# Attention and mixture-of-experts block on one core: ten units of the shared expert ahead of the expert loop instead of eight, laid in by quarters; two instead of four last scatters in one lane; another order of the last sums

**Profiler page.** One profiled execution on the slowest core, in us unless ns is written; L12 is line 12 of the kernel. 1 busy time (PEld: TensorE's weight loads), 2 busy tenths in 40 slices (PEclk: granted clock), 3 DMA queues, 4 the chain that ended last, 5 costly groups with the idle time before them and its releaser, 6 DMA issues.

```text
span 579.8 us, 6266 instructions
## 1 busy us (share of the span) xinstructions
PE 536.4 (93%) x2087; PEld 290.6 (50%) x2087; DVE 245.3 (42%) x641; ACT 161.8 (28%) x342; POOL 224.6 (39%) x221
## 2 busy tenths in 40 slices
PE   4999999678799999999999999999999999999835
PEld 2545545444355555555555555555555555554312
DVE  0786779999612232222222321223222322325535
ACT  3775797673011111211111111111211111120000
POOL 3052155642343354434444444434633363432200
PEclk9999999999999999999999999999999999999969
DMA  8947386789277999989999999999999999868487
GB/s 278 355 167 274 85 290 222 278 300 364 65 271 210 312 280 303 285 261 327 286 278 308 329 299 274 331 277 269 316 300 273 303 308 326 224 121 261 90 298 298
DMA packets 53704, 155.06 MB, mean 267 GB/s; under 512 B 7264, under 2 KB 8800, under 8 KB 52128
## 3 DMA queue, kind: packets, MB, share of 16 engines
q1 hardware_dynamic: 34944, 109.74, 52.3%
q0 software_dynamic: 16320, 40.39, 30.1%
q10 hardware_dynamic: 2400, 4.46, 2.2%
HBM read 116.28 MB, written 38.28 MB: 267 GB/s over the span
## 4 chain that ended last, share of the span: by engine, by line
PE 57%; DMA 18%; DVE 10%; issue 8%; SPq 2%; ACT 2%; POOL 2%; POOLq 0%; DVEq 0%; ACTq 0%
PE bank L870 22%; DMA out<-y,table 12%; PE bank L727 7%; PE bank L738 6%; PE bank L855 4%; PE bank L829 4%; PE bank L640 4%; PE bank L852 3%; PE bank L845 3%; DMA raw_down<-in_sh_down 3%; DMA odd_sum<-y,table 3%; DVE bn L1130 1%; DVE x L1127 1%; PE bank L836 1%; DVE ones_hi L1192 1%
## 5 line engine op out<-in xcount | busy, mean ns | idle before, releaser
L870 PE MATMUL bank<-gu_w,gxT 128*128 128x384 f32 x512 | 178.9, 493 | 2.2 <-ACT gxT L1058 2.2
L870 PEld LDWEIGHTS bank<-gu_w,gxT 128*128 128x128 f32 x512 | 93.2, 190 | 79.8 <-issue 28.9
L563 POOL DMA_INDIRECT out<-y,table x34 | 54.1, 1591 | 199.6 <-DVE y L1360 166.2
L1346 DVE TENSOR_TENSOR hid<-bank,eg 128x192 f32<-128x192 f32 x64 | 22.9, 358 | 178.9 <-ACT eg L1066 178.9
L1066 ACT ACTIVATE eg<-bank 128x192 f32<-128x192 f32 x64 | 21.2, 332 | 275.6 <-PE bank L870 275.6
L727 PE MATMUL bank<-xnT,upT 128*128 128x512 f32 x192 | 86.2, 595 | 1.6 <-ACT sg L973 1.5
L569 POOL DMA_INDIRECT gx<-rows_dram,table x64 | 63.1, 985 | 27.7 <-issue 19.2
L1360 DVE TENSOR_SCALAR y<-bank,gx 128x512 f32<-128x512 f32 x64 | 45.1, 746 | 54.1 <-PE bank L855 54.1
L640 PE MATMUL bank<-w,h1T 128*128 128x512 f32 x128 | 57.7, 593 | 0.0
L738 PE MATMUL bank<-downT,shid 128*128 128x512 f32 x96 | 44.9, 611 | 11.6 <-DVE shid L1232 11.6
L727 PEld LDWEIGHTS bank<-xnT,upT 128*128 128x128 f32 x192 | 34.9, 190 | 39.1 <-issue 36.4
(11 more groups left out here) (179 smaller groups left out, 511.5 us busy)
## 6 DMA issues: line engine op xcount, KB each, us to landing
gu_w<-in_gate_up SPq DMA_DIRECT2D x64, 768.0 KB, 6.8
dn_w<-in_down SPq DMA_DIRECT2D x32, 768.0 KB, 5.4
x<-in_x SPq DMA_DIRECT2D x4, 1024.0 KB, 14.0
feat_dram<-feat SPq DMA_DIRECT2D x16, 256.0 KB, 3.4
out<-shid SPq DMA_DIRECT2D x8, 512.0 KB, 4.1
odd_sum<-shid SPq DMA_DIRECT2D x8, 512.0 KB, 4.9
rows_dram<-rows ACTq DMA_DIRECT2D x4, 1024.0 KB, 10.0
gu_w<-out SPq DMA_DIRECT2D x4, 1024.0 KB, 8.1
```

What stands on the lines that cost most here:

```text
L563: pool.indirect_dma_start(sums[lane(e)], bass.IndirectOffsetOnAxis(ap=table[:, e:e + 1], axis=0), y[:, e % YB, :], None, compute_op=ALU.ad ...
L870: last = nc.tensor.matmul(GU[e % 2][:, 0:2 * I], gxT[:, e % 2, c, :], gu_w[:, e % U, c, :], start=(c == 0), stop=(c == KC - 1))
```

**Timings so far.**

- time, median of 3 runs: 582.22 us (580.47 to 582.86)
- profiled execution, its own time: 581.39 us
- its span: 579.8 us
- TensorE (PE) busy: 536.4 us, 93%
- VectorE (DVE) busy: 245.3 us, 42%
- ScalarE (ACT) busy: 161.8 us, 28%
- GpSimd (POOL) busy: 224.6 us, 39%
- moved by DMA: 155.06 MB, 267 GB/s over the span

**Computes.**

```python
x = x + gat_layers(ctx_512, layernorm(x))           # two graph attention layers
xf = layernorm(x)                                    # input of the experts
...
scores = softmax(xf @ gate_w.T)
topk_w, topk_idx = top_k(scores, 6)
buf_tok, buf_w = slots(topk_idx, topk_w)             # (64, 128): token and weight of each slot
gx = xp[buf_tok]                                     # gather
gu = einsum('ech,ehi->eci', gx, gate_up_proj)
g, u = split(gu, 2)
eo = einsum('eci,eih->ech', silu(g) * u, down_proj) * buf_w[..., None]
routed = zeros.at[buf_tok].add(eo)                   # scatter with add
shared = silu(xf @ shared_gate_w.T) * (xf @ shared_up_w.T) @ shared_down_w.T
return x + routed + shared
```

**Patch.** Units get an order of their own (`seq`): all six up units of batches 0 and 1 come first. Ten units up (before: six up and two down) run ahead of the loop, and they are laid between the other work of TensorE in single chunks (`fill`, 40 chunks in 16 places) rather than as whole units. The waits for a bank follow the new order. ScalarE and VectorE do their parts of these units at other places, the Silu of the first one between two uses of Exp. `LAST` goes from 4 to 2, so that expert 61 scatters into `odd_sum`. After the loop the merges of the second sum and the units up come before the merges of the first sum, and the last batch's rows get the unit down before the last merge; the load of batch 2 of the second sum waits for the last scatter to be sent. The load of `w0` moves from the queue of SyncE to that of ScalarE.

```diff
@@ -41,8 +41,8 @@
 UP2 = U // 2
 GX = 8
 YB = 8
-LAST = 4
-EARLY = 8
+LAST = 2
+EARLY = 10
 LATE = 10
 EXP_FLOOR = -87.336
 SLO = 8
@@ -291,11 +291,19 @@
         turn = {what: at_ for at_, what in enumerate(order)}
-        units = 10
+        ups = [[(b, r) for r in range(2 * SC)] for b in range(B)]
+        downs = [[(b, 2 * SC + t) for t in range(TB)] for b in range(B)]
+        seq = ups[0] + ups[1] + downs[0] + ups[2] + downs[1] + downs[2] + ups[3] + downs[3]
+        total_units = len(seq)
         def first_unit(e):
-            return EARLY + min(e * (units * B - EARLY - LATE) // (E - U - 1), units * B - EARLY - LATE)
+            return EARLY + min(e * (total_units - EARLY - LATE) // (E - U - 1), total_units - EARLY - LATE)
+
+        def bank_before(u):
+
+            mine = [v for v in range(u) if seq[v][1] % 2 == seq[u][1] % 2]
+            return seq[mine[-1]] if mine else None
         sums = [a["out"], nc.dram_tensor("odd_sum", (T, D), F32, kind="Internal").ap()]
@@ -352,10 +360,7 @@
                 def store_last(h):
                     here = slice(h * TB // 2, (h + 1) * TB // 2)
-                    if h == 0:
-                        sp.wait_ge(total_ready, NT - TB // 2)
-                    else:
-                        sp.wait_ge(x3_ready, NT)
+                    sp.wait_ge(total_ready, NT - TB // 2 + h * TB // 2)
                     sp.dma_start(a["out"][(B - 1) * N:B * N, :].rearrange("(p t) d -> p t d", t=TB)[:, here, :],
                                  k.x[:, (B - 1) * TB:B * TB, :][:, here, :]).then_inc(out_stored, 16)
@@ -374,8 +379,6 @@
                                  ).then_inc(dn_in[q % UP2], 16)
                 load_nodes(0)
-                sp.dma_start(w0[:].rearrange("f (h o) -> f h o", h=H),
-                             a["W0"].rearrange("h f o -> f h o")).then_inc(w0_in, 16)
                 sp.dma_start(w1[:].rearrange("p h c o -> p h (c o)"),
                              a["W1"].rearrange("h (p c) o -> p h (c o)", c=KC)).then_inc(w1_in, 16)
                 load_nodes(1)
@@ -419,9 +422,8 @@
                 sp.wait_ge(x3_ready, NT - TB)
                 load_sum(1, 0)
                 load_sum(1, 1)
-                sp.wait_ge(sent, 1)
+                sp.wait_ge(sent, 2)
                 load_sum(1, 2)
-                sp.wait_ge(sent, 2)
                 sp.wait_ge(y_ready, E - YB + TB)
                 sp.wait_ge(added[0], 16 * sum(lane(d) == 0 for d in range(E - YB + TB)))
                 load_sum(1, B - 1)
@@ -714,26 +716,40 @@
                                                 of[:, :, lo_, :], start=(lo_ == 0), stop=(lo_ == SLO - 1))
                     return last
-                def half_up(b, s, g):
-
-                    m = b * SC + s
-                    if s == 0 and b:
-                        pe.wait_ge(x3_ready, b * TB)
-                    elif m:
-                        pe.wait_ge(shid_ready if g else sg_ready, m)
+                def bank_free(u):
+
+                    before = bank_before(u)
+                    if before is None:
+                        pe.wait_ge(l1_exp, NT)
+                    elif before[1] >= 2 * SC:
+                        pe.wait_ge(x3_ready, before[0] * TB + before[1] - 2 * SC + 1)
                     else:
-                        pe.wait_ge(l1_exp, NT)
-                    for c in range(KC):
+                        pe.wait_ge(shid_ready if before[1] % 2 else sg_ready, before[0] * SC + before[1] // 2 + 1)
+
+                def half_up(u, chunks=range(KC)):
+
+                    b, r = seq[u]
+                    s, g = r // 2, r % 2
+                    if 0 in chunks:
+                        bank_free(u)
+                    for c in chunks:
                         last = nc.tensor.matmul(UP[g][:], k.upT[:, c, g * SI + s * P:g * SI + (s + 1) * P],
                                                 xnT[:, c, b * N:(b + 1) * N], start=(c == 0), stop=(c == KC - 1))
-                    last.then_inc(sup_done, 1)
-
-                def shared_down(b, t):
-                    n = b * TB + t
-                    if t >= 2:
-                        pe.wait_ge(x3_ready, n - 1)
-                    else:
-                        pe.wait_ge(shid_ready, b * SC + SC)
+                    if KC - 1 in chunks:
+                        last.then_inc(sup_done, 1)
+
+                def fill(n):
+
+                    for step in range(filled[0], filled[0] + n):
+                        half_up(step // KC, (step % KC,))
+                    filled[0] += n
+
+                filled = [0]
+
+                def shared_down(u):
+                    b, t = seq[u][0], seq[u][1] - 2 * SC
+                    pe.wait_ge(shid_ready, b * SC + SC)
+                    bank_free(u)
                     for s in range(SC):
                         last = nc.tensor.matmul(UP[t % 2][:], shid[b % 2][:, s, t * P:(t + 1) * P], k.downT[:, s, :],
                                                 start=(s == 0), stop=(s == SC - 1))
@@ -741,11 +757,10 @@
                 def unit(u):
-                    b, r = u // units, u % units
-                    if r < 2 * SC:
-                        half_up(b, r // 2, r % 2)
+                    if seq[u][1] < 2 * SC:
+                        half_up(u)
                     else:
-                        shared_down(b, r - 2 * SC)
+                        shared_down(u)
                 pe.wait_ge(consts, 1)
                 nodes_turn(0)
@@ -778,39 +793,51 @@
                         gate(0)
                     if n == 14:
                         turn_logits(0)
-                unit(0)
+                fill(4)
                 xn_turn(6)
                 xn_turn(7)
                 place(0)
+                fill(1)
                 gate(1)
+                fill(1)
                 turn_logits(1)
-                unit(1)
-                for t in range(TB):
-                    xn_turn(2 * TB + t)
+                fill(3)
+                xn_turn(8)
+                xn_turn(9)
+                fill(2)
+                xn_turn(10)
+                xn_turn(11)
                 place(1)
                 gate(2)
+                fill(1)
                 turn_logits(2)
-                unit(2)
+                fill(6)
                 invert(0)
-                for t in range(TB):
-                    xn_turn(3 * TB + t)
+                xn_turn(12)
+                xn_turn(13)
+                fill(1)
+                xn_turn(14)
+                xn_turn(15)
+                fill(1)
                 gate(3)
+                fill(1)
                 turn_logits(3)
                 place(2)
                 invert(1)
+                fill(1)
                 invert_rest()
-                unit(3)
+                fill(4)
                 place(3)
-                unit(4)
+                fill(4)
                 invert(2)
                 pe.wait_ge(cross2_ready, 1)
                 collect(RFIN, cross2, k.pick_z, lambda lo_: lo_).then_inc(spare_done, 1)
-                unit(5)
+                fill(5)
                 invert(3)
+                fill(1)
                 pe.wait_ge(cross_ready, 1)
                 collect(LIST, cross, k.pick_a, lambda lo_: SLO - 1 - lo_).then_inc(fin_done, 1)
-                for u in range(6, EARLY):
-                    unit(u)
+                fill(4)
                 def statistics():
                     pe.wait_ge(stats_ready, 1)
@@ -882,7 +909,7 @@
                 down_first(PAIRS - 1)
                 down_rest(PAIRS - 1)
                 statistics()
-                for u in range(units * B - LATE, units * B):
+                for u in range(total_units - LATE, total_units):
                     unit(u)
             @block.scalar
@@ -972,6 +999,8 @@
                         act.wait_ge(shid_ready, m - 1)
                     nc.scalar.activation(sg[:, m % 2, :], UP[0][:], ACT.Silu).then_inc(sg_ready, 1)
+                act.dma_start(w0[:].rearrange("f (h o) -> f h o", h=H),
+                              a["W0"].rearrange("h f o -> f h o")).then_inc(w0_in, 16)
                 act.dma_start(b0t[:], a["b0"].rearrange("h o -> (h o)").rearrange("(p c) -> p c", c=KC)).then_inc(b0_in, 16)
                 act.dma_start(b1bc[:], a["b1"].rearrange("h o -> (h o)").rearrange("(u d) -> u d", u=1)
                               .broadcast_to([P, H * O])).then_inc(b1_in, 16)
@@ -1020,20 +1049,21 @@
                 copy_logits(1)
                 store_rows(1)
                 gate_exp(0)
+                silu(0, 0)
                 for t in range(TB):
                     norm(2 * TB + t)
                 for t in range(TB):
                     copy_xn(2 * TB + t)
                 gate_exp(1)
+                silu(0, 1)
                 copy_logits(2)
-                silu(0, 0)
                 store_rows(2)
                 for t in range(TB):
                     norm(3 * TB + t)
                 for t in range(TB):
                     copy_xn(3 * TB + t)
```

(44 more changed lines are left out.)

**Estimate beforehand.** TensorE was taken to bound the loop, and VectorE to set the pace between 98 and 152 us. The terms -7 + 1.5 - 0.5 - 4 - 2 = -12 gave 570.2 us, 8 times in 10 between 565.0 and 577.0.

**Outcome.** New time over old: 0.9718, so faster.

The kernel after took 565.88 us (median of 4 runs, 563.79 to 566.21) against 582.12 us before (4 runs, 580.47 to 582.86): ratio 0.9718, 95% interval 0.9693 to 0.9743. The profiled execution after has a span of 563.7 us, before 579.8 us.

A forecast was written before the change was run, and what follows sets the result against it.

The forecast's parts named there:

- the load of w0: Before the loop: moving this load from SyncE's to ScalarE's queue gives about -0.5 us.
- the tail: After the loop: -4 us for one scatter less in sequence, -2 us for the new order of merges and units.
- The loop: Expert loop: units worth 8.6 us leave it, some 1.5 us may return as waits for weights; counted -7 us.
- Ahead of the loop: Between 98 and 152 us: 12 more chunks, 10.3 us, must fit 13.35 us of TensorE's idle time; counted +1.5 us.
- The two more table switches of ScalarE: Ahead of the loop: 1.28 us each, adding 2.6 us in the 586.5 us case; chance of slower 0.03.
- the lane: After the loop: three scatters in sequence instead of four, loads of the second sum beside the last two; -4 us.
- the order: After the loop: units down overlap the merges, stores of the last rows come about 2 us earlier; -2 us.
- each link: After the loop: scatters run one after another, 5 to 6 us each when nothing else moved.

The follow-up runs named there:

- four in the lane: The kernel after with `LAST` put back from 2 to 4, the new order after the loop kept: 574.27 us, ratio 0.9831.
- old order: The kernel after with the order of merges, units, last loads and last stores put back, `LAST` = 2 kept: 573.07 us, ratio 0.983.
- units alone: The kernel after with w0, `LAST` = 4 and the whole tail put back, leaving `seq`, `EARLY` = 10 and the chunks: 575.12 us, ratio 0.9857.

**Why the prediction was right in direction, and where its terms missed.**

The prediction was 570.2 us, with a range of 565.0 to 577.0; the kernel took 565.88 us, 0.9718 of before (0.9693 to 0.9743). The time lies near the lower end of the range, and it owes its place there to two terms that were too small, the load of w0 and the tail. The gain of about 16 us has two main sources. The loop over the experts is 6.9 us shorter (368.2 to 361.3 us), because units worth 8.6 us of TensorE's time left a loop in which TensorE is busy nearly all the time (140.00 of 140 us between 298 and 438 us). And the tail behind the loop is 9.0 us shorter (52.65 to 43.65 us), because in the longer lane three scatters instead of four wait for one another there and, at the same time, the shared expert's last units no longer stand behind the addition of the first sum (a merge), which waits for the last scatter. Moving the load of w0 adds 2.1 us, and the stage between the first loads and the table of slots gives 2.0 us back.

**The loop: size right by luck, reason wrong.** The forecast priced four fewer ups and two more downs at 3.44 and 2.58 us, 8.6 us, and took 1.5 us off for DMA engines near their limit. The loop did shrink by 6.9 us, but not for that reason: between 298 and 438 us TensorE was busy 140.00 of 140 us at 304 GB/s, so the weights kept up. The missing 1.7 us went at the loop's start. There TensorE had waited 1.73 us for the first gathered rows, the granted clock between 159 and 163 us was 0.61 and 0.53, and the first eight product instructions of an expert, 2.82 us long before, took 4.51 us in each of the three other traces with the same units and a wait of 1.7 to 1.8 us. With one unit down moved into that wait the clock stayed at 1.00, the eight took 2.82 us, and the loop shrank by 11.15 us, against 11.2 us by the units' prices. The Trainium skill, TensorE: Matmul & The Clock Gate, Part 1: The HAM clock gate (the "warmup" mystery), says that the gate has these two levels, 1.2 and 2.4 GHz, and follows how busy TensorE has been, and that where a change falls differs from run to run of one kernel. The first half agrees with these rows: the granted clock was 0.50 between 160 and 162 us in the kernel after, half of full speed. One trace of each kernel cannot show the second half.

**Ahead of the loop: right.** Forecast was that 12 more chunks (quarters of a unit up), 10.3 us, would go into 13.35 us of idle time at a cost of 1.5 us; the table came 1.95 us later counted from the end of the first loads. TensorE's idle time there fell to 5.3 us. VectorE had one more step (0.6 us) and waited 1.6 us for TensorE in three places that cost it nothing before, and 0.6 us less for rows gathered for the attention layers. The quarters matter for the table: with the same ten units laid in whole, the table came 3.2 us later, one wait of VectorE alone being 2.8 us; the kernel took 0.9764 of before (0.9706 to 0.9823), which is not clear of the kernel after's interval. The two more table switches of ScalarE that were feared cost VectorE no wait that the trace shows. The first, at 103.83 us, fell into ScalarE's wait for the norms' inputs. The second, back at 114.12 us, left TensorE waiting 2.75 us for logits at 118.71 us, but VectorE, which sets the pace there, waited for nothing between 114.77 and 126.83 us.

**w0: the term was four times too small.** Forecast was 0.5 us. With that load alone moved from SyncE's queue to ScalarE's, the span shrank by 2.0 us and the time to 0.997 of before (0.9949 to 0.999). Two rows of the trace of before had it: TensorE waited 3.50 us for w0 itself, until 8.66 us, and behind w0 SyncE's next load took 2.72 us to issue. With w0 moved TensorE began with it at 5.85 us and the next load took 0.58 us to issue. Of that lead 2.28 us were left at the first transpose of `gate_raw`, where TensorE waits for `raw_down`, a later load of SyncE's queue. From 30 to 98 us in the kernel before TensorE was busy 67.18 of 68 us, and from 98 to 152 us VectorE 51.44 of 54, so nearly all of it arrives at the end. The Trainium skill, DMA: Bandwidth & Descriptors, section Issuing engines are not separate DMA queues, says that issuing from several engines saves only the sequencer's time. Here the gain was larger: the load of `raw_down` was issued 1.2 us earlier and also landed 1.0 us sooner after its issue (15.4 instead of 16.4 us), and the DMA engines moved 340 instead of 315 GB/s in the first 27 us. Why they did is not shown.

**The tail: this step failed, in size and in kind.** The forecast added -4 for the lane and -2 for the order, as if each stood alone. Measured was -9.0 together; the lane alone gave 2.4 to 3.7 us and the order alone nothing (where several kernels share a cell, their range stands in it):

```
tail from the end of the loop to the end of the span, us
                    four in the lane      two in the lane
old order             52.4 to 53.7            50.0
new order                 52.95            42.7 to 44.3
```

In measured times, with either part left out the kernel took about 0.983 of before (0.9786 to 0.9875 with four in the lane, 0.9774 to 0.9887 with the old order), with both 0.9718. With neither, the units' new order alone took 0.9857 (0.9821 to 0.9894) and w0's move alone 0.997, together an estimated 0.983. The reason lies in what ends the tail. It ends after the first sum has been loaded, which needs the last scatter, and after the last units down, which need all units up; and VectorE serves both in one program order. With the old order and two in the lane the last scatter landed at 537.27 us, 10 us sooner than with four, but VectorE then waited 8.16 and 6.03 us for loads of the second sum, with its steps of the units up behind them; TensorE waited 6.8 us for those steps, and the units down began at 552.47 us. The second sum came late because its last scatter, expert 61's, now stood in its lane: its loads were issued 4.4 us behind the loop's end, not 4.8 us before it. With both parts they are as late (4.2 us), but VectorE's next step of a unit up stands ahead of the addition that waits for them. With the new order and four in the lane the units were in time and the last scatter was not: it landed at 547.5 us, 27.6 us after the loop's end. Only both together bring both ends forward, the scatter to 17.8 us after the loop and the units down to 543.44 us, 23.4 us after it (33.6 before). From 537.88 us, when a load of the second sum has landed, VectorE then works nearly without a gap until it is done.

Some 1.5 us of the 9.0, by an estimate from the two times of these units, are TensorE's clock, which the forecast did not have. Before, TensorE had waited 11.55 us for VectorE when the last units down began, the granted clock was 0.50 and 0.55 between 560 and 564 us, and the 24 instructions took 12.07 us; after, behind a wait of 1.77 us, the clock was 1.00 and they took 10.57 us.

The scatters themselves were also mis-sized. The forecast took 5 to 6 us for each link (one scatter that waits for the one before it), and counted 4 us for one link less. Before, the first two links took 9.00 and 7.18 us, with the loads of the second sum, issued at 522.38 us, beside the first; with four in the lane and such loads beside them they took 9.00 and 9.19 us. After, expert 61's scatter goes in the second lane, so these loads are issued at 524.26 us, when the first link, 5.43 us long, has landed. That the loads are what lengthens a link is likely and not shown: in the kernel after they ran beside the second link too, and it took 5.73 us. The chain from the loop's end to the last landing shrank by 7.9 us, of which one link is about 5.

**What to carry to other kernels.**

Where a kernel ends when the later of two chains ends, the gains of two changes there need not add up (here 2.4 to 3.7 us and nothing alone, 9.0 us together): read both chains' ends from the trace, and ask for each change alone which chain it leaves last. An engine that serves both chains in program order (here VectorE) ties them together, so whatever waits for a transfer should stand behind whatever another engine waits for. Work taken out of a loop that one engine fills was worth its full price here (11.15 us of 11.2), once it went into that engine's gaps ahead of the loop and left no wait at the loop's start. A load that an engine waits for first should not stand in one queue behind others, if the trace shows a wait for it: here that was worth 2.0 us.

**What the runs showed of the hardware.**

The clock at the loop's start was not expected. In the kernel after, in the units alone, and with either part of the tail put back, TensorE waited 1.7 to 1.8 us for the first gathered rows, and the granted clock then fell (0.57 to 0.72 between 159 and 163 us), though the engine had been busy 4.99 of 5 us between 147 and 152 us. With whole units the wait was 1.69 us, and before it TensorE had also waited 0.79 us for VectorE at 154.2 us; the clock stayed at 1.00 between 159 and 167 us. With no wait for the rows (the kernel before, w0 alone moved, one more unit down) it did not fall there either. In the tail of the kernel after, TensorE waited 1.77 us for VectorE ahead of the last units down, and the clock stayed at 1.00 from 544 to 554 us. So at the loop's start every fall followed such a wait, but the wait does not settle it: what else decides stays open.

The price of one scatter that adds 128 rows to a sum in HBM was not one number. Behind the loop, in the kernel before and with four in the lane, the first two links took 7.18 to 9.19 us, with loads of a sum under way, and the last two 4.78 to 5.18 us, with none. The loads alone do not settle it: in the kernel after the second link took 5.73 us with them under way.
